# The last pair's table product put ahead of its weight product

**Trace summary.** How to read it: one execution, slowest core, us unless ns; L and a number is a source line. 1 busy time by engine, 2 the same in 40 slices (tenths; PEclk the granted TensorE clock), 3 DMA queues, 4 the chain that set the end, 5 groups by cost and what they waited for, 6 DMA issues and landing times.

```text
span 551.4 us, 9465 instructions
## 1 busy us (share of the span) xinstructions
PE 546.7 (99%) x2331; PEld 436.0 (79%) x2331; DVE 422.0 (77%) x464; ACT 391.8 (71%) x591; POOL 439.5 (80%) x202
## 2 busy tenths in 40 slices
PE   9999999999999999999999999999999999999997
PEld 4788888888888888888888888888888888888885
DVE  7888778778777787777787787777777877877865
ACT  5986776767777777767667767777776676676773
POOL 3589787887887887877977878878778779778785
PEclk9999999999999999999999999999999999999999
DMA  8947655655656656557556556566565575575323
GB/s 237 277 136 252 217 175 179 222 165 184 195 181 195 193 181 197 175 167 224 180 167 210 176 185 202 176 193 189 168 214 184 175 203 176 175 215 166 115 114 114
DMA packets 57306, 102.68 MB, mean 186 GB/s; under 512 B 6449, under 2 KB 40498, under 8 KB 57298
## 3 DMA queue, kind: packets, MB, share of 16 engines
q1 hardware_dynamic: 56402, 101.80, 59.7%
q10 hardware_dynamic: 896, 0.79, 0.5%
HBM read 69.01 MB, written 33.55 MB: 186 GB/s over the span
## 4 chain that ended last, share of the span: by engine, by line
PE 99%; DVEq 0%; issue 0%; DVE 0%
PE g_ps L581 86%; PE o_ps L645 11%; PE o_ps L593 1%; PE g_ps L597 1%; PE g_ps L672 0%; PE o_ps L610 0%; DVEq L89 0%; DVE idle L462 0%; DVE res L539 0%; DVEq L538 0%
## 5 line engine op out<-in xcount | busy, mean ns | idle before, releaser
L581 PE MATMUL g_ps<-w,xt_lo 128*128 128x512 f32 x1016 | 402.3, 396 | 0.0
L581 PE MATMUL g_ps<-w,xt_hi 128*128 128x512 f32 x1016 | 401.5, 395 | 0.0
L342 ACT ACTIVATE gg<-g_ps 64x512 fp32r<-64x512 f32 x252 | 149.5, 593 | 122.4 <-PE g_ps L581 119.1
L581 PEld LDWEIGHTS g_ps<-w,xt_lo 128*128 128x128 f32 x1016 | 191.3, 188 | 46.2
L581 PEld LDWEIGHTS g_ps<-w,xt_hi 128*128 128x128 f32 x1016 | 190.5, 188 | 46.0 <-issue 0.6
L263 POOL TENSOR_TENSOR res<-res,both 128x1024 f32<-128x1024 f32 x62 | 149.7, 2415 | 87.2 <-DVE both L499 87.2
L477 DVE TENSOR_TENSOR gg<-g_ps,gg 64x512 fp32r<-64x512 f32 x252 | 173.6, 689 | 48.3 <-ACT gg L342 42.3
L499 DVE TENSOR_TENSOR both<-o_ps,low 64x1024 f32<-64x1024 f32 x124 | 151.6, 1222 | 68.3 <-ACT low L365 66.4
L257 POOL TENSOR_TENSOR xt_lo<-xt,xt_hi 128x1024 fp32r<-128x1024 f32 x62 | 149.3, 2409 | 9.4 <-ACT xt_hi L329 9.4
L267 POOL TENSOR_TENSOR res<-res,bias_bc 128x1024 f32<-128x1024 f32 x64 | 137.8, 2154 | 0.0
L365 ACT ACTIVATE low<-o_ps 64x1024 f32<-64x1024 f32 x124 | 125.7, 1014 | 3.1 <-PE o_ps L645 1.6
(11 more groups left out here) (39 smaller groups left out, 35.7 us busy)
## 6 DMA issues: line engine op xcount, KB each, us to landing
res<-in_x_dram SPq DMA_DIRECT2D x64, 512.0 KB, 4.3
xq<-in_x_dram SPq DMA_DIRECT2D x252, 128.0 KB, 3.2
out_dram<-res SPq DMA_DIRECT2D x62, 512.0 KB, 3.0
out_dram<-res SPq DMA_DIRECT2D x3, 256.0 KB, 2.0
xq<-in_x_dram ACTq DMA_DIRECT2D x4, 128.0 KB, 3.7
wq_words<-in_L_ffn_w_q_dram SPq DMA_DIRECT2D x4, 128.0 KB, 4.4
table<-in_L_cond_weights_dram SPq DMA_DIRECT2D x2, 256.0 KB, 5.4
wq_words<-in_L_ffn_w_q_dram ACTq DMA_DIRECT2D x4, 64.0 KB, 3.0
```

The source lines that it names most:

```text
L342: nc.scalar.activation(gg[two][b][rows(b), cols(h)], g_ps[two][h][rows(b), :], ACT.Copy).then_inc(s_ghi, 1)
L581: last = nc.tensor.matmul(g_ps[two][h][:, :], part[two][:, k, :], w[:, k, cols(h)], start=(k == 0 and part is xt_hi), stop=(k == KT - 1 an ...
```

**Starting point.**

- median of 3 runs: 554.11 us (552.99 to 554.65)
- the profiled execution, device time: 553.26 us
- the profiled execution, span: 551.4 us
- TensorE busy: 546.7 us (99%)
- ScalarE, VectorE, GpSimd busy: 391.8, 422.0, 439.5 us
- share of TensorE in the chain that ended last: 99%
- granted TensorE clock: 1.00

**Computes.**

```python
W = weights[condition]                           # per batch, 64 x 64, one of 16
g = jnp.einsum('bct,bcd->bdt', x, W)             # x: 128 x 64 x 1024 float32
w = w_q.astype(jnp.float16) * scale[None, :]     # 1024 x 1024
out = x + jnp.einsum('bsi,io->bso', g, w) + bias
```

**Patch.** For the last pair the order of the two products is turned around. Its x is loaded whole early (`end_x`). In pairs 52 to 55 ScalarE writes the high part of one batch's half and GpSimd the low part, a piece a pair (`end_g`); ScalarE picks the table entries in pairs 52 and 54 (`end_w`). In pairs 56 and 57, after 6 of the 8 blocks of the first half of stage 2, TensorE multiplies one batch by its table entry (2 matmuls) into the `g_ps` buffer that the next pair will use; ScalarE and VectorE move it out and add its halves (`end_y`). SyncE rearranges `end_y` into `xq` by 16 small transfers within SBUF, 8 each in its periods 59 and 60. The last pair is then transposed and multiplied by the weight like any other, and the sum is added straight from `g_ps`. The 8 matmuls, the split and the table picks after it are gone. ScalarE issues the middle one of the three last stores. The last three rounds of four pairs are written out instead of the last one.

```diff
+    FIRST_SPLIT = LAST - 11
+    FIRST_THIRD = FIRST_SPLIT + GP
+    FIRST_MOVE = LAST - 4
+    END_BLOCKS = 6
...
-        end_w = [sb(f"end_w_{n}", [P, P], fp32r) for n in ("hi", "lo")]
-        end_g = [sb(f"end_g_{n}", [P, O], fp32r) for n in ("hi", "lo")]
+        end_x = sb("end_x", [P, T], fp32)
+        end_g = [sb(f"end_g{b}", [P, T], fp32r) for b in range(BP)]
+        end_w = [sb(f"end_w{b}", [P, 2 * D], fp32r) for b in range(BP)]
+        end_y = sb("end_y", [P, T], fp32)
...
-        end_ps = g_ps[(LAST - 1) % TWO]
...
             one(0)
-            with eng.Fori(1, ROUNDS - 1) as r:
+            with eng.Fori(1, ROUNDS - 3) as r:
                 one(r)
-            one(ROUNDS - 1)
+            for r in range(ROUNDS - 3, ROUNDS):
+                one(r)
...
             def period(pair, s, r):
-                if exists(pair + SLOTS):
+                if exists(pair + SLOTS) and not (isinstance(pair, int) and pair + SLOTS == LAST):
...
-                if exists(pair + 1):
+                if isinstance(pair, int) and FIRST_MOVE <= pair < FIRST_MOVE + BP:
+                    b = pair - FIRST_MOVE
+                    sp.wait_ge(s_xt, LAST - SLOTS + 1)
+                    sp.wait_ge(s_end_y, b + 1)
+                    for q in range(b * NQ // BP, (b + 1) * NQ // BP):
+                        for g in GROUPS:
+                            sp.dma_start(xq[LAST % SLOTS][g * Q:(g + 1) * Q, q, :],
+                                         end_y[q * Q:(q + 1) * Q, g * TQ:(g + 1) * TQ]).then_inc(s_end_xq, DMA)
+                if exists(pair + 1) and not (isinstance(pair, int) and pair + 1 == LAST):
...
+                if isinstance(pair, int) and pair == SLOTS - 1:
+                    sp.dma_start(end_x[:, :], x_pairs[LAST, :, :]).then_inc(s_end_x, DMA)
                 if isinstance(pair, int) and pair - 2 >= LAST - 1:
                     if pair - 2 == LAST - 1:
...
                     else:
...
-                            sp.wait_ge(s_end_res, n + 1)
-                            sp.dma_start(out_pairs[LAST, :, c], res[LAST % SLOTS][:, c]).then_inc(s_last_out, DMA)
+                            if n != 1:
+                                sp.wait_ge(s_end_res, n + 1)
+                                sp.dma_start(out_pairs[LAST, :, c], end_x[:, c]).then_inc(s_last_out, DMA)
                 elif exists(pair - 2):
...
             def add_bias(s, r):
...
+            def end_low(b, h):
+                pool.wait_ge(s_end_hi, HALVES * b + h + 1)
+                nc.gpsimd.tensor_tensor(end_g[b][rows(1 - b), cols(h)], end_x[rows(b), cols(h)],
+                                        end_g[b][rows(b), cols(h)].bitcast(fp32), ALU.subtract).then_inc(s_end_lo, 1)
             def first_low(pair, ks):
                 if ks.start >= KH:
...
-            for n in range(2):
-                nc.gpsimd.memset(end_w[n][:, :].bitcast(fp32), 0.0).then_inc(s_end_zero, 1)
...
                 if exists(pair + 1):
...
                     take_low(pair + 1, (s + 1) % TWO)
-                if exists(pair):
+                if isinstance(pair, int) and pair == LAST:
+                    pool.wait_ge(s_end_lo, GP)
+                    nc.gpsimd.tensor_tensor(end_x[:, :], end_x[:, :], bias_bc[:, :], ALU.add).then_inc(s_end_xb, 1)
+                elif exists(pair):
...
+                if isinstance(pair, int) and FIRST_SPLIT <= pair < FIRST_THIRD:
+                    pool.wait_ge(s_xb, pair + 1)
+                    end_low(*divmod(pair - FIRST_SPLIT, HALVES))
+                    pool.wait_ge(s_end_lo, pair - FIRST_SPLIT + 1)
...
             take_down(1)
...
-            def end_high(h):
-                act.wait_ge(s_g, HALVES * LAST + h + 1)
-                nc.scalar.activation(end_g[0][:, cols(h)], g_ps[LAST % TWO][h][:, :], ACT.Copy).then_inc(s_end_hi, 1)
-            def end_pick():
-                act.wait_ge(s_end_zero, 2)
-                for b in range(BP):
-                    c = act.value_load(cond_sb[0:1, LAST * BP + b:LAST * BP + b + 1], min_val=0, max_val=S - 1)
-                    for n in range(2):
-                        nc.scalar.activation(end_w[n][rows(b), rows(b)],
-                                             parts[rows(b), bass.ds(c, 1), n * D:(n + 1) * D].bitcast(fp32)
-                                             .rearrange("p a d -> p (a d)"), ACT.Copy).then_inc(s_end_w, 1)
+            def end_high(b, h):
+                act.wait_ge(s_end_x, DMA)
+                nc.scalar.activation(end_g[b][rows(b), cols(h)], end_x[rows(b), cols(h)], ACT.Copy
+                                     ).then_inc(s_end_hi, 1)
+            def end_pick(b):
+                c = act.value_load(cond_sb[0:1, LAST * BP + b:LAST * BP + b + 1], min_val=0, max_val=S - 1)
+                nc.scalar.activation(end_w[b][:, :],
+                                     parts[:, bass.ds(c, 1), b * D:(b + 2) * D].bitcast(fp32)
+                                     .rearrange("p a d -> p (a d)"), ACT.Copy).then_inc(s_end_w, 1)
+            def end_take_down(b, two):
+                act.wait_ge(s_end_o, b + 1)
+                for h in range(HALVES):
+                    nc.scalar.activation(end_y[rows(b), cols(h)], g_ps[two][h][rows(1 - b), :], ACT.Copy
+                                         ).then_inc(s_end_down, 1)
             def end_turn():
...
-                end_high(0)
             def period(pair, s, r):
                 if isinstance(pair, int) and pair >= LAST:
                     if pair == LAST:
...
-                        end_pick()
...
                     else:
-                        end_high(1)
+                        act.wait_ge(s_end_res, 2)
+                        act.dma_start(out_pairs[LAST, :, END_PIECES[1]], end_x[:, END_PIECES[1]]
+                                      ).then_inc(s_last_out, DMA)
...
                 if isinstance(pair, int) and pair < 3:
...
                 if exists(pair + 1):
...
                     take_high(pair + 1, (s + 1) % TWO)
+                if isinstance(pair, int) and FIRST_SPLIT <= pair < FIRST_THIRD:
+                    b, h = divmod(pair - FIRST_SPLIT, HALVES)
+                    end_high(b, h)
+                    if h == 0:
+                        end_pick(b)
+                if isinstance(pair, int) and FIRST_THIRD <= pair < FIRST_THIRD + BP:
+                    end_take_down(pair - FIRST_THIRD, (s + 1) % TWO)
                 if exists(pair):
...
             def transpose(pair, s, r, two):
-                dve.wait_ge(s_xq[s], DMA * NQ * (r + 1))
+                if isinstance(pair, int) and pair == LAST:
+                    dve.wait_ge(s_end_xq, DMA * NQ * NQ)
+                else:
+                    dve.wait_ge(s_xq[s], DMA * NQ * (r + 1))
...
-            def end_low(h):
-                dve.wait_ge(s_end_hi, h + 1)
-                nc.vector.tensor_tensor(end_g[1][:, cols(h)], g_ps[LAST % TWO][h][:, :],
-                                        end_g[0][:, cols(h)].bitcast(fp32), ALU.subtract).then_inc(s_end_lo, 1)
+            def end_add_up(b, two):
+                for h in range(HALVES):
+                    dve.wait_ge(s_end_down, HALVES * b + h + 1)
+                    done = nc.vector.tensor_tensor(end_y[rows(b), cols(h)], g_ps[two][h][rows(b), :],
+                                                   end_y[rows(b), cols(h)], ALU.add)
+                done.then_inc(s_end_y, 1)
             def end_sum(h, c):
-                end = res[LAST % SLOTS]
-                dve.wait_ge(s_xb, PAIRS)
-                dve.wait_ge(s_end_o, h + 1)
-                nc.vector.tensor_tensor(end[:, c], end_ps[h][:, c.start - h * NH:c.stop - h * NH], end[:, c], ALU.add
-                                        ).then_inc(s_end_res, 1)
+                dve.wait_ge(s_end_xb, 1)
+                dve.wait_ge(s_g, HALVES * LAST + h + 1)
+                nc.vector.tensor_tensor(end_x[:, c], g_ps[LAST % TWO][h][:, c.start - h * NH:c.stop - h * NH],
+                                        end_x[:, c], ALU.add).then_inc(s_end_res, 1)
             def end_turn():
...
-                end_low(0)
             def period(pair, s, r):
                 if isinstance(pair, int) and pair >= LAST:
...
                     else:
-                        end_low(1)
...
                 if exists(pair + 2):
...
+                if isinstance(pair, int) and FIRST_THIRD <= pair < FIRST_THIRD + BP:
+                    end_add_up(pair - FIRST_THIRD, (s + 1) % TWO)
                 if exists(pair):
...
                 if exists(pair - 1):
...
+            def end_third(b, two):
+                pe.wait_ge(s_ghi, GP * (FIRST_THIRD + b))
+                pe.wait_ge(s_glo, GP * (FIRST_THIRD + b))
+                pe.wait_ge(s_end_w, b + 1)
+                pe.wait_ge(s_end_hi, HALVES * (b + 1))
+                pe.wait_ge(s_end_lo, HALVES * (b + 1))
+                for h in range(HALVES):
+                    last = nc.tensor.matmul(g_ps[two][h][:, :], end_w[b][:, :], end_g[b][:, cols(h)],
```

(36 more changed lines are left out.)

**After the run.** About level: a run takes 0.18% less time than it did.

The changed kernel takes 553.09 us (median of 17 runs, 552.67 to 553.49). The kernel before, over 17 runs, takes 554.03 us (552.99 to 555.08). The ratio is 0.9982, with a 95% interval of 0.9974 to 0.9989: faster by 0.94 us.

The account below looks back on a forecast made before the run. The prediction took TensorE to bound the kernel, with 99% of the chain that ended last and no gap. Its terms, -2.15 - 0.1 + 0.93 + 0.3 = -1.0 us, gave 553.1 us, range 552.2 to 554.2.

Parts of the forecast that it names:

- within 0.3%: Outcome forecast for the changed kernel's time against the kernel before: neither faster nor slower by over 0.3%, chance 0.71.
- a shorter ending: Last two-piece sum of VectorE needs only the last stage 2 matmul, beginning near 545.98 us: 2.15 us saved.
- The price on TensorE: 4 table matmuls added in pairs 56 and 57, at 0.23 us each: 0.93 us more.
- The stall in pair 57: VectorE and ScalarE about 1 us late after moving the first batch out in pair 56: TensorE stalls 0.3 us.
- 0.5 us of push: Pair 57: the two extra matmuls push TensorE later too, by 0.5 us, which is taken off the lateness.
- 0.1 us of slack: VectorE's low part of the previous pair ends at 455.78 us, the table matmuls' slot is 455.89: 0.1 us later.
- The step that failed: the stores: At the ending, letting ScalarE issue the middle store may give another 0.1 us, an estimate.
- What was put at nothing: The 12 unrolled pairs (written-out rounds) and the 16 small transfers should cost nothing.
- The 16 small transfers: SyncE's rearranging transfers should cost nothing, as SyncE has periods to spare.

**Why the prediction was right, and where a term was off.**

The prediction was 553.1 us (552.2 to 554.2), with "within 0.3%" the likeliest at 0.71. The kernel took 553.09 us, against 554.03 before, 0.17% less. The mechanism was right: a shorter ending, paid for in part on TensorE. That the total agrees to 0.01 us is luck, since four terms were missed or mis-sized and nearly cancel, as told below.

**Main cause.** The kernel is faster because the last pair's table product no longer stands between the last weight matmul and the last sum. Before, the last sum of VectorE started 2.65 us after the last weight matmul (545.48 to 548.13 us); now it is 0.50 us (547.52 to 548.02). With that product left out altogether the kernel took 551.93 us against 554.07, 2.14 us less. The prediction had 2.15 for it. After its price, some 0.5 to 0.6 us of the 0.94 are shown to come from the move. The rest may belong to the three rounds written out along with it, as told below.

**The price on TensorE.** The product was moved, not removed: 4 matmuls in pairs 56 and 57, forecast at 0.93 us. With these 4 issued twice the kernel took 554.12 us, 1.03 us more, so they are paid in full. The traces show TensorE without a gap in the loop, so they find no free slot, and the gain is what the ending returns minus this and minus the waits that the move brings.

**The stall in pair 57.** The prediction expected VectorE and ScalarE about 1 us late there and a stall of 0.3 us; its own terms (1 us, less 0.5 us of push, less 0.1 us of slack) would have made 0.4. The trace shows 0.31 us: VectorE adds up the first batch in pair 56 and ends its low part in pair 57 at 490.37 us, when the slot was at 490.23, and from the weight matmul ahead of the two table matmuls to the one behind them it is 1.01 us (490.00 to 491.01), where three slots take 0.70. From one low part's end to the next it is 9.31 us (481.06 to 490.37), where the 36 matmuls of a pair take 8.39 us, so VectorE came 0.92 us late. Two other traces with the same order show a stall of 0.17 and 0.25 us. With the table matmuls put after all 8 blocks instead of 6 it was gone from the trace and the kernel took 552.64 us.

**The step that failed: the stores.** The prediction added 0.1 us of gain for letting ScalarE issue the middle one of the last stores. With SyncE issuing all three the kernel took 553.08 us, and from the last sum to the end of the span it was 3.42 us, against 3.46 to 3.48 us with ScalarE: the traces show no gain from that step, and the times alone could not tell 0.1 us. The Trainium skill, "DMA: Bandwidth & Descriptors", section "Issuing engines are not separate DMA queues", says that starting transfers from several engines saves only the time to initiate them, usually small beside the transfer; 553.08 against 553.09 us agrees with that. The prediction also had no term for what comes back behind the last sum. From the start of that sum to the end of the span it is 3.27 us before and 3.42 to 3.48 us in four traces of the changed kernel and its variants, and 3.44 us with the product left out. That is 0.15 to 0.2 us. In the changed kernel the last three stores took 2.2 to 2.4 us each to land, where those before took 2.0. They are issued right behind the two of pair 62 (lines at 546.00 and 547.77 us), and that they crowd each other is what I take for the cause. With the product left out and all stores on SyncE they also follow at once (544.95 and 546.71 us), and the last two took 2.2 us; but no run spaced them out, so it is not shown. Both errors make the forecast too low, by 0.3 us together.

**What the prediction left out: the turn to the last pair.** There TensorE waits for VectorE ahead of the table matmuls of pair 62, 0.26 us before and 0.75 us after. Of these 0.49 us 0.31 come from ScalarE's two picks of table entries, which differ from execution to execution, but 0.15 us from its move of the product right behind them: it starts 0.37 us behind the second pick in all four traces with the moved product and 0.22 us in all four without it. Why is not shown. With the picks equally close the wait was 0.22 and 0.26 us in kernels without the moved product and 0.40 and 0.41 us in kernels with it.

**What was put at nothing and is not settled: the written-out rounds.** The kernel before with its last three rounds written out, and nothing else, took 553.69 us against 554.07, a ratio of 0.9988 (0.9980 to 0.9997). With seven written out it was 554.27 us against 554.04, no change, so it is no price of each looped round. From the first weight matmul to the last sum the trace with three has 539.12 us and the kernel before 539.16 us; with seven it is 539.44 us, where 0.3 us is a longer wait in the turn to the last pair. So the stretch of the matmuls does not show the 0.4 us, but the changed kernel has the same three rounds written out, and against that kernel it gains 0.60 us (553.69 to 553.09) and not 0.94. The other 0.3 us or so are not shown to come from the moved product. The 16 small transfers do not show on TensorE's path.

**Why the total agrees.** The forecast was -1.0 us. It was too good by 0.1 us for the store, 0.2 us behind the last sum and some 0.15 us in the turn. Against these stands the 0.4 us by which the median with three rounds written out lies lower. They nearly cancel.

**What one trace could not tell.** The profiled executions, 553.26 us before and 553.41 us after, would have said "no gain". The one before had a first weight matmul at 8.97 us against 9.29, and picks 0.31 us closer together in the turn to the last pair. Neither is of the change. Measured from the first weight matmul to the last sum, and with the picks made equal, the changed kernel is shorter by 0.43 + 0.31 = 0.74 us; with the 0.2 us that come back behind the last sum 0.5 us are left, near the 0.60 us against the kernel with three rounds written out. The medians of before and after differ by 0.94 us, and their interval of 0.9974 to 0.9989 is 0.6 to 1.4 us.

The kernel before spreads over 2.1 us in its 17 runs and the changed one over 0.8. On record this goes with three written-out rounds and not with the moved product: the kernel with the old ending and three of them stays within 1.04 us in 12 runs, while the one with seven spreads over 2.0 us in 11. Three sources of spread were seen: the time at which the first weights arrive (first weight matmul between 8.93 and 9.71 us in eight traces), a clock at 1.2 GHz in the opening (1.5 us, in one), and late last stores (1.5 us, in one). The clock is one reason for the slower runs of the kernel before: of 45 later runs of it 7 have a mean granted clock of 0.995 to 0.998, and they take 554.84 to 556.87 us, while none of the changed kernel's 17 is under 0.999. Why three written-out rounds would matter for this no run shows.

**What to carry to other kernels.**

When one engine runs without a gap, work moved out of the ending pays its full price on that engine: the gain is the chain that the ending loses (2.15 us here) minus the busy slots that come back (0.93 us) and the waits that the move brings (0.31 us in pair 57). Place the moved work where what it waits for has long been ready; two blocks later in the same pair took that stall away. And when a change is worth 0.2%, line up the traces at fixed points (first matmul, last sum, end) and take out what the change does not touch, before believing either the spans or a single median. A side change that should cost nothing (here the written-out rounds) needs a run of its own with enough repeats: with it alone the median was 0.4 us lower.

**What the runs showed that I had not expected.**

ScalarE's read of a condition into a register takes 274 to 888 ns, median 287, and in the turn to the last pair this reaches TensorE: its stall ahead of stage 3 there was 0.22 to 0.75 us in eight traces. In the four where ScalarE's two picks followed each other at once it was 0.22 to 0.41 us, in the four with 0.33 to 0.39 us between them 0.51 to 0.75 us. Both kinds hold two kernels with the moved product and two without it, and in both the two with it have the longer stalls (0.40 and 0.41 us against 0.22 and 0.26; 0.74 and 0.75 against 0.51 and 0.55).

A matmul with 512 columns, each with its own weights to load, starts every 233 ns at a granted clock of 1.00. The Trainium skill, "TensorE: Matmul & The Clock Gate", section "Wait — 56ns, not 53.3ns?", gives 215.7 ns for back-to-back matmuls of that width at the full clock and 426.7 ns at the low one. The low one agrees with the 0.43 us seen in one opening; at the full clock this kernel is 8% above the page's figure in every trace, and the measurement decides.

In one execution, of the kernel with the table matmuls after all 8 blocks, TensorE waited 1.87 us ahead of its first weight matmul (at most 1.39 us in the seven other traces). It ran on at full pace for some 1.5 us, and then the granted clock was 0.52 from 11 to 14.2 us, its level of 1.2 GHz. From the first weight matmul to the last sum that execution took 539.94 us. The 539.16 us of the kernel before, less 2.15 us of ending, plus 0.93 us for the table matmuls and 0.48 us, give 538.42 us for it (0.48 us is its longer stall ahead of stage 3 in the last pair), so the low clock cost 1.5 us.
